# Two layer norms in a row, the second derived from the first one's variance, in a graph-network and mixture-of-experts kernel

## The chip, the cores and the metric

The kernel runs on one core of a Trainium2 chip. The metric is the device time of one execution in microseconds, smaller being better; the time given is the median of three runs. A core has a matrix engine (PE; its weight loads are PEld), a vector engine (DVE), a scalar engine (ACT), GpSimd (POOL, which here issues every indirect DMA) and SyncE (SP), each with its own instruction stream that runs strictly in order, and semaphores between them. A name with q (PEq, ACTq, POOLq) is the sequencer of that engine.

## What is computed

```python
def _layernorm(x, eps=1e-05):
    m = mean(x); v = var(x)
    return (x - m) / sqrt(v + eps)

def gnn(h):                       # 12500 rows of 256, 200000 edges
    agg = segment_sum(h[src], dst)
    z = (1.0 + eps) * h + agg
    z = relu(z @ W1 + b1) @ W2 + b2
    ln = layernorm(z + h) * gamma + beta
    return relu(ln)

def ffn(x):                       # 8 experts, the best 2 of each row
    xn = layernorm(x) * gamma + beta
    logits = xn @ Wr + br
    w = softmax(top_2(logits))
    return sum of w[e] * (gelu(xn @ W1[e] + b1[e]) @ W2[e] + b2[e])

x = x + gnn(_layernorm(x))
x = x + ffn(_layernorm(x))        # ffn begins with a norm of its own
```

So the rows that go to the experts are normed twice in a row, by the outer `_layernorm` and by the norm inside `ffn`, with nothing between them.

## The kernel before, in words

A first stage norms all rows and writes them to a table in DRAM. The second stage, nearly all of the time, goes over 25 steps of 512 rows (4 windows of 128 rows each). Its code per engine is `first_step`, `body(b, s)` for b from 1 to 23 (20 of them in a loop of two), `last_body` and the rest of `tail`. A body has 32 slots; each engine runs through `for n in range(SLOTS)` and issues in slot n what the function lists for n, so the order on every engine is written out by hand. Body b mixes four kinds of work.

- **Edges.** POOL gathers source rows from the table in batches of four indirect DMAs (`gather_batch`, L631) into a ring of eight batches. DVE makes a 128x512 matrix of ones and zeros for each batch (`onehots`, L1378), after it has read the window's numbers and made a shifted iota (`open_window`, L1388). PE multiplies the two and sums a window in PSUM (`sum_edges`, L798): it waits for the one-hot at L794, and for a gathered batch inside `sum_new`; the first batch of each window is one that already lay in the ring. A window takes 3 to 18 batches, more in the later steps.
- **The graph network** of 512 rows: `add_z`, `turn_z`, `gnn1`, `gnn2`, `residual`.
- **The norms.** `moments` takes mean and variance (L1446, L1450), `deviations_1` and `deviations_2` make 1/sqrt(v + eps) by Newton steps on 128x4 values (L58 to L79) and the shift (L1462), and ACT's `apply` (L1136) scales and shifts the 512 rows. There are three of these in a chain: the norm of `r`, then gamma, beta, relu and the residual x give `y` (L1482); the outer norm of `y` into `t`; the FFN's norm of `t` into `rows`. Then `affine_rows` on DVE (L1496, L1498) applies the FFN's gamma and beta. `store_y` (L1207) writes `y` to the output on ACT's queue.
- **Routing and experts.** `turn_x` (L878) and `route` (L889) make the logits; `top_two`, `choose`, `rank_rows` and `places` find each row's expert and its place. POOL waits for the places (`wait_places`, L653), sends the rows there with eight indirect DMAs (`send`, L637) and later adds the experts' results to the output (`add_tile`, L647). In between, each body from 3 on runs eight expert tiles of 128 rows through PE, ACT and DVE (`turn_tile`, `high_tile`, `low_tile`, `expert_in` L925, `gelu` L1164, `rest_of_gelu` L1621, `expert_out` L942, `scale_out` L1177). Bodies 1 and 2 prepare the experts' weights instead (`prepare`).

POOL's order is counted in batches: `serve(0)` of a step, which begins with one `add_tile` and then `wait_places`, stands two batches behind the last batch of the step's third window (`APART`). PE runs `route` in slot 1 of the next body, behind `sum_edges` of exactly that window in slot 0. `wait_places` runs 25 times; in this text wait b is the one that ends in body b, and body b is counted from the end of wait b to the end of wait b + 1.

The slots that the change touches, before: DVE runs `moments(y)` in slot 18, `deviations_1` and `deviations_2` in 19 and 20, `second_moments` in 23, the deviations again in 24 and 25, `affine_rows` in 27, `onehots(4b+5)` in 28, `add_z(0)` in 29, and in 31 `pick_tiles`, `add_z(1)` and `onehots(4b+6)`. ACT runs `apply(t, y)` and `store_y` in 22 and `apply(rows, t)` in 27, behind `rows_are_sent(b)`, a wait for all sends of the earlier steps. The last two tiles of a body stand beside this: `rest_of_gelu(6)` and `low_tile(7)` in slot 22 of DVE, `rest_of_gelu(7)` in 25, `expert_out(7)` in slot 29 of PE, one slot before `sum_edges(4b+5)`.

Of the kernel before, what the change touches and what calls it, by code (L numbers as in the profile page):

```python
# [28 lines left out]
EPS = 1e-5  # L29
# [22 lines left out]
assert FLUSH % NT == 0 and (TAIL + 1) * P > 2 * P * WPS + E * (P - 1)  # L52


def rsqrt_seed(dve, chain, y, var, tmp):

    ve, hv, a = tmp
    dve.tensor_scalar(ve, var, EPS, None, ALU.add).then_inc(chain, 1)  # L58
    dve.wait_ge(chain, 1)
    dve.sem_inc(chain, -1)  # L60
    dve.tensor_scalar(hv, ve, -0.5, None, ALU.mult)
    dve.tensor_scalar(a.bitcast(I32), ve.bitcast(I32), 1, None, ALU.logical_shift_right).then_inc(chain, 1)
    dve.wait_ge(chain, 1)
    dve.sem_inc(chain, -1)
    dve.tensor_scalar(y.bitcast(I32), a.bitcast(I32), -1.0, RSQRT_SEED, ALU.mult, ALU.add).then_inc(chain, 1)
    dve.wait_ge(chain, 1)
    dve.sem_inc(chain, -1)
    newton(dve, chain, y, tmp)
# [15 lines left out]
def gnn_moe_kernel(nc, x, src_cols, dst_cols, dst_rows, gW1, gb1, gW2, gb2, geps, ggamma, gbeta,  # L84
# [3 lines left out]
    with ExitStack() as ctx:  # L88
# [38 lines left out]
        chain = sem("chain")  # L127
# [948 lines left out]
        def _(act):  # L1076
# [54 lines left out]
            def apply(dst, v, ready):  # L1131

                act.wait_ge(dev_ready, 1)
                act.sem_inc(dev_ready, -1)
                for i in range(WPS):
                    ins = act.activation(dst[:, i, 0:D], v[:, i, :], ACT.Identity, bias=small[:, 4, i:i + 1],  # L1136
                                         scale=small[:, 3, i:i + 1])
                ins.then_inc(ready, 1)
# [102 lines left out]
            def first_step():  # L1241
# [16 lines left out]
                norm_x(1, 1, 0)  # L1258
                y_is_free()
                apply(t, r, applied)  # L1260
                apply(t, y, applied)
                apply(rows, t, scaled)
                store_y(0)
                copy_xT(0, mA, mA_free)
                copy_xT(1, mB, mB_free)

            def body(b, s):
                for n in range(SLOTS):
# [21 lines left out]
                        y_is_free()  # L1290
                    if n == 15:
                        apply(t, r, applied)
                    if n == 22:
                        apply(t, y, applied)
                        store_y(b)
                    if n == 27:
                        rows_are_sent(b)
                        apply(rows, t, scaled)
                    if n == 31:
                        copy_xT(0, mA, mA_free)  # L1300
                        copy_xT(1, mB, mB_free)
# [26 lines left out]
            def last_body():  # L1328
# [16 lines left out]
                relu_a(1, mB, mB_free)  # L1345
                y_is_free()
                apply(t, r, applied)
                apply(t, y, applied)
                store_y(b)
                apply(rows, t, scaled)  # L1350
                copy_xT(0, mA, mA_free)
                copy_xT(1, mB, mB_free)

# [11 lines left out]
        def _(dve):  # L1365
# [87 lines left out]

            tmp = [small[:, n, 0:WPS] for n in range(3)]

            def deviations_1():
                rsqrt_seed(dve, chain, rstd, bmv[:, :, 1], tmp)

            def deviations_2():
                newton(dve, chain, rstd, tmp)  # L1460
# [17 lines left out]
            def add_x(s):  # L1478
# [5 lines left out]
                settle()  # L1484
                dve.sem_inc(xw_free, 1)
                dve.sem_inc(y_done, 1)

            def second_moments():
                dve.wait_ge(applied, 1)
                dve.sem_inc(applied, -1)  # L1490
                moments(t)

            def affine_rows():
                dve.wait_ge(scaled, 1)
# [173 lines left out]
            def first_step():  # L1668
# [31 lines left out]
                ln_beta()  # L1700
                add_x(0)
                moments(y)
                deviations_1()
                deviations_2()
                second_moments()
                deviations_1()
                deviations_2()
                add_z(0)
                add_z(1)
# [3 lines left out]
            def body(b, s):  # L1713
                for n in range(SLOTS):
# [31 lines left out]
                    if n == 18:  # L1746
                        moments(y)
                    if n == 19:
                        deviations_1()
                    if n == 20:  # L1750
                        deviations_2()
                    if n == 23:
                        second_moments()
                    if n == 24:
                        deviations_1()
                    if n == 25:
                        deviations_2()
                    if n == 27:
                        affine_rows()
                    if n == 31 and not (isinstance(b, int) and b + 1 < FFN_FROM):  # L1760
                        pick_tiles(NT, True)
# [22 lines left out]
            def last_body():  # L1784
# [26 lines left out]
                ln_beta()  # L1811
                add_x(0)
                moments(y)
                deviations_1()
                deviations_2()
                second_moments()
                deviations_1()
                deviations_2()
                affine_rows()

# [42 lines left out]
```

## Time and profile before

| | |
|---|---|
| median of 3 runs | 3410.24 us (3402.22 to 3416.93) |
| profiled execution | 3409.51 us, span 3407.2 us |
| busy share of the span | POOL 64%, PE 58%, DVE 44%, PEld 37%, ACT 29% |
| granted TensorE clock, mean | 0.798 of full speed |
| POOL's gathers (L631) | 1568, 1565.1 us busy |
| POOL's sends (L637) and adds (L647) | 200 and 215, 202.1 and 359.6 us busy |

The share of an engine is its busy time by the span. Between two indirect DMAs POOL shows 0.30 us that is not counted as busy. No engine is busy all the time, so the time has to be read from who waits for whom in each body.

### The profile page before, as it was taken

What the parts mean: (1) busy time and instruction counts of PE and PEld (TensorE: products, weight loads), DVE (VectorE), ACT (ScalarE), POOL (GpSimd) and SP (SyncE); (2) the same over time, 40 slices, a digit from 0 to 9 for tenths busy, and PEclk for the clock granted to TensorE, in tenths of its full rate; (3) what the DMA queues carried; (4) which work ended last, traced back from release to release, by engine and by line L of the source; (5) the groups of instructions that cost most, each with busy time, mean ns of one, the idle gap of its engine ahead of it and who ended that gap; (6) DMA issues with size and microseconds to landing.
All of it is one profiled execution on the core that took longest, in us unless ns stands there. A gap on an engine that the chain in (4) does not pass through costs nothing. (4 is left out here: it accounts for less than half of the span.)

```text
span 3407.2 us, 69778 instructions
## 1 busy us (share of the span) xinstructions
PE 1976.7 (58%) x12257; PEld 1253.5 (37%) x12258; DVE 1484.5 (44%) x4657; ACT 1000.8 (29%) x2493; POOL 2180.3 (64%) x2013
## 2 busy tenths in 40 slices
PE   0144366666666676666665666565556364468726
PEld 0022244444444444434443444343333141245414
DVE  6745555454455544454444544442515142122231
ACT  5312233333333332333322332231212030024213
POOL 3465436655566765667667777777777777777622
PEclk9976688888878887888887888786868585579858
DMA  7534324433344443444444444444444343445422
GB/s 242 178 117 127 112 72 99 100 82 95 96 102 99 109 100 91 104 107 116 101 101 112 116 108 114 115 114 110 124 99 124 96 116 108 115 117 115 84 57 33
DMA packets 275740, 368.42 MB, mean 108 GB/s; under 512 B 99227, under 2 KB 215835, under 8 KB 275103
## 3 DMA queue, kind: packets, MB, share of 16 engines
q0 software_dynamic: 115824, 261.68, 30.6%
q10 hardware_dynamic: 71134, 66.90, 6.8%
q1 hardware_dynamic: 88144, 33.36, 3.8%
q14 instruction: 485, 3.97, 0.4%
q8 instruction: 153, 2.51, 0.3%
HBM read 273.96 MB, written 87.82 MB: 106 GB/s over the span
## 5 line engine op out<-in xcount | busy, mean ns | idle before, releaser
L631 POOL DMA_INDIRECT ring<-normed_rows,idx_now x1568 | 1565.1, 998 | 547.1 <-issue 430.0
L798 PE MATMUL psum<-ring,onehot 128*128 x1968 | 658.2, 479 | 827.2 <-PEq L794 804.0
L798 PEld LDWEIGHTS psum<-ring,onehot 128*128 x1968 | 214.2, 109 | 1214.3 <-issue 1124.6
L925 PE MATMUL psum<-xhi,w1hi 128*128 128x128 f16 x1720 | 416.5, 251 | 177.1 <-PEq L919 174.3
L647 POOL DMA_INDIRECT out<-ys,node x215 | 359.6, 1673 | 220.6 <-POOLq L646 148.2
L1164 ACT ACTIVATE g<-psum,fb1s 128x128 f32<-128x128 f32 x860 | 245.2, 368 | 831.8 <-ACTq L1162 827.1
L637 POOL DMA_INDIRECT routed_rows<-rows,pos x200 | 202.1, 1011 | 373.7 <-POOLq L653 320.4
L925 PE MATMUL psum<-xlo,w1hi 128*128 128x128 f16 x1720 | 409.0, 247 | 0.0
L925 PE MATMUL psum<-xhi,w1lo 128*128 128x128 f16 x1720 | 406.6, 245 | 1.2
L1378 DVE TENSOR_TENSOR onehot<-iota_k,dst_f 128x512 f32 x492 | 341.2, 695 | 140.8 <-DVEq L1375 132.2
L1621 DVE TENSOR_TENSOR hid_lo<-g,hid_hi 128x512 f16<-128x512 f32 x215 | 149.3, 694 | 425.9 <-DVEq L1620 418.1
L925 PEld LDWEIGHTS psum<-xhi,w1hi 128*128 x1720 | 189.8, 110 | 244.1 <-issue 223.2
L942 PE MATMUL psum<-w2hi,hid_hi 128*128 x860 | 249.3, 290 | 6.8 <-PEq L938 5.7
L942 PE MATMUL psum<-w2lo,hid_hi 128*128 x860 | 247.6, 288 | 0.0
L942 PE MATMUL psum<-w2hi,hid_lo 128*128 x860 | 246.2, 286 | 0.0
L1616 DVE TENSOR_TENSOR xlo<-psum,xhi 128x256 f16<-128x256 f32 x215 | 90.3, 420 | 349.8 <-DVEq L1615 349.5
L1156 ACT ACTIVATE xhi<-psum 128x256 f16<-128x256 f32 x215 | 81.2, 378 | 435.8 <-ACTq L1155 435.3
L1437 DVE TENSOR_TENSOR r<-r,psum 128x512 f32<-128x512 f32 x50 | 34.3, 687 | 390.7 <-DVEq L1436 390.7
L925 PEld LDWEIGHTS psum<-xhi,w1lo 128*128 x1720 | 188.9, 110 | 17.6 <-issue 8.1
L925 PEld LDWEIGHTS psum<-xlo,w1hi 128*128 x1720 | 191.9, 112 | 0.0
L855 PE MATMUL psum<-zT,gW1s 128*128 128x256 f32 x400 | 154.8, 553 | 7.2 <-PEq L852 7.2
L1177 ACT ACTIVATE ys<-psum,tile_in 128x256 f32<-128x256 f32 x215 | 100.8, 469 | 168.6 <-ACTq L1176 163.7
(204 smaller groups left out, 2689.8 us busy)
## 6 DMA issues: line engine op xcount, KB each, us to landing
tile_in<-routed_rows ACTq DMA_DIRECT2D x215, 136.0 KB, 2.3
ring<-normed_rows,idx_now POOLq DMA_INDIRECT x1568
xin<-in_x SPq DMA_DIRECT2D x10, 1280.0 KB, 8.7
normed_rows<-pair SPq DMA_DIRECT2D x10, 1280.0 KB
xw<-in_x ACTq DMA_DIRECT2D x25, 512.0 KB, 3.9
out<-y ACTq DMA_DIRECT2D x25, 512.0 KB
ys<-in_ffn_W ACTq DMA_DIRECT2D x16, 512.0 KB, 3.9
idx_now<-in_src_cols SPq DMA_DIRECT2D x398, 2.0 KB
```

The source lines that it names most:

```text
L631: pool.indirect_dma_start(ring[:, (g * U + j) * 2 * D:(g * U + j + 1) * 2 * D], None, table, bass.IndirectOffsetOnAxis(ap=idx_now[:, g, j: ...
L637: pool.indirect_dma_start(xs, bass.IndirectOffsetOnAxis(ap=pos[:, j, i:i + 1], axis=0), rows[:, i, :], None).then_inc(done, 16)
L647: pool.indirect_dma_start(out, bass.IndirectOffsetOnAxis(ap=node[:, q:q + 1], axis=0), ys[:, q, :], None, compute_op=ALU.add).then_inc(add ...
L798: ins = pe.matmul(agg(bank), onehot[:, bass.ds(at + j * P, P)], ring[:, bass.ds(row + j * 2 * D, 2 * D)], start=start and j == 0, stop=False)
L855: ins = pe.matmul(bank[:, j * D:(j + 1) * D], gW1s[:, k, j * P:(j + 1) * P], zT[:, k, :], start=(k == 0), stop=(k == KD - 1))
L925: ins = pe.matmul(f1(m)[:, c * P:(c + 1) * P], w[:, bass.ds(here, P)], v[:, k * P:(k + 1) * P], start=(n == 0), stop=(n == 3 * KD - 1))
L942: ins = pe.matmul(f2, v[m % 2][:, k * P:(k + 1) * P], w[:, bass.ds(here, D)], start=False, stop=(k == KH - 1 and v is hid_lo))
L1164: ins = act.activation(g32[m % 2][:, c * P:(c + 1) * P], f1(m)[:, c * P:(c + 1) * P], ACT.Gelu, bias=fb1s[:, bass.ds(at + c, 1)], scale=1. ...
L1177: act.activation(ys[:, m % NT, :], f2, ACT.Copy, scale=tile_flat[:, bass.ds(gate, 1)])
L1378: dve.tensor_tensor(onehot[:, bass.ds(to, U * P)].rearrange("p (t e) -> p t e", t=U), iota_k[:, half, :].unsqueeze(1).broadcast_to([P, U, P]),
L1616: dve.tensor_tensor(xlo[:], xsT, xhi[:], ALU.subtract).then_inc(xlo_ready, 1)
L1621: dve.tensor_tensor(hid_lo[m % 2][:], g32[m % 2][:], hid_hi[m % 2][:], ALU.subtract).then_inc(lo_ready, 1)
```

## The change

The mean of a normed row is 0 and its variance is v / (v + eps), where v is the variance of `y`. The two norms in a row are thus one with the factor 1/sqrt(v (1 + eps) + eps^2) and the first one's mean. The change computes this factor from the first variance. It drops `apply(t, y)` on ACT and `second_moments` with its two deviations on DVE, in every step; `apply(rows, y)` takes the place of `apply(t, y)` in slot 22, `affine_rows` moves from slot 27 to 23, `store_y` from 22 to 19, and `rows_are_sent` from 27 to 22.

```diff
-def rsqrt_seed(dve, chain, y, var, tmp):
+def rsqrt_seed(dve, chain, y, var, tmp, scale=1.0, shift=EPS):
     ve, hv, a = tmp
-    dve.tensor_scalar(ve, var, EPS, None, ALU.add).then_inc(chain, 1)
+    dve.tensor_scalar(ve, var, scale, shift, ALU.mult, ALU.add).then_inc(chain, 1)
...
@@ ACT, first_step and last_body
                 apply(t, r, applied)
-                apply(t, y, applied)
-                apply(rows, t, scaled)
                 store_y(0)
+                apply(rows, y, scaled)
...
@@ ACT, body
+                    if n == 19:
+                        store_y(b)
                     if n == 22:
-                        apply(t, y, applied)
-                        store_y(b)
-                    if n == 27:
                         rows_are_sent(b)
-                        apply(rows, t, scaled)
+                        apply(rows, y, scaled)
...
-            def deviations_1():
-                rsqrt_seed(dve, chain, rstd, bmv[:, :, 1], tmp)
+            def deviations_1(scale=1.0, shift=EPS):
+                rsqrt_seed(dve, chain, rstd, bmv[:, :, 1], tmp, scale, shift)
...
@@ DVE, first_step and last_body
                 moments(y)
-                deviations_1()
-                deviations_2()
-                second_moments()
-                deviations_1()
+                deviations_1(1.0 + EPS, EPS * EPS)
                 deviations_2()
...
@@ DVE, body
                     if n == 19:
-                        deviations_1()
+                        deviations_1(1.0 + EPS, EPS * EPS)
                     if n == 20:
                         deviations_2()
                     if n == 23:
-                        second_moments()
-                    if n == 24:
-                        deviations_1()
-                    if n == 25:
-                        deviations_2()
-                    if n == 27:
                         affine_rows()
```

The changed kernel's lines have other numbers (L1613 is L1621 of before, L1488 is L1496, L1375 is L1378). `hid_lo` is written by `rest_of_gelu`, `xhi` by `high_tile`, `ys` by `scale_out`; `bstats<-t` is `second_moments`.

DVE in a body of the loop, slots 23 to 25, before:

```order
L1446 BN_STATS bstats<-t 128x6 x4
L1450 BN_AGGR bmv<-bstats 128x2 x4
L58 TENSOR_SCALAR small<-bmv 128x4
L61 TENSOR_SCALAR small<-small 128x4
L62 TENSOR_SCALAR small<-small 128x4
L65 TENSOR_SCALAR small<-small 128x4
L73 TENSOR_TENSOR small<-small 128x4
L76 TENSOR_TENSOR small<-small 128x4
L79 SCALAR_TENSOR_TENSOR small<-small 128x4
L1621 TENSOR_TENSOR hid_lo<-g_1,hid_hi 128x512
```

and now:

```order
L1488 TENSOR_TENSOR rows<-rows,fgB 128x4x256
L1490 TENSOR_TENSOR rows<-rows,fbB 128x4x256
L1613 TENSOR_TENSOR hid_lo<-g_1,hid_hi 128x512
L1397 REGISTER_ALU
L1403 COMPARE_AND_BRANCH
L1391 UNCONDITIONAL_BRANCH
L1373 ISA
L1375 TENSOR_TENSOR onehot<-iota_k,dst_f 128x512
```

The second moments and their first deviations are gone from ahead of the last tile's `hid_lo`, and `affine_rows` stands there.

DVE in the same body, slots 26 to 28, up to the next window's iota, before:

```order
L1396 ISA
L1394 COMPARE_AND_BRANCH
L1406 UNCONDITIONAL_BRANCH
L1496 TENSOR_TENSOR rows<-rows,fgB 128x4x256
L1498 TENSOR_TENSOR rows<-rows,fbB 128x4x256
L1386 ISA
L1386 TENSOR_LOAD held_row
L1387 REGISTER_ALU
L1387 TENSOR_LOAD new_row
L1388 REGISTER_ALU
L1388 TENSOR_SCALAR iota_k<-iota,base 128x128
```

and now:

```order
L1393 ISA
L1391 COMPARE_AND_BRANCH
L1403 UNCONDITIONAL_BRANCH
L1383 ISA
L1383 TENSOR_LOAD held_row
L1384 REGISTER_ALU
L1384 TENSOR_LOAD new_row
L1385 REGISTER_ALU
L1385 TENSOR_SCALAR iota_k<-iota,base 128x128
```

The window that PE sums next is opened with no norm work ahead of it.

ACT in the same body, from `high_tile(7)` in slot 22 on, before:

```order
L1156 ACTIVATE xhi<-psum 128x256
L1136 ACTIVATE t<-y,small 128x256 x4
L1207 ISA
L1207 DMA out<-y 128x4x256
L1177 ISA
L1177 ACTIVATE ys<-psum,tile_in 128x256
```

and now:

```order
L1156 ACTIVATE xhi<-psum 128x256
L1146 REGISTER_ALU
L1136 ACTIVATE rows<-y,small 128x256 x4
L1177 ISA
L1177 ACTIVATE ys<-psum,tile_in 128x256
```

`rows` is made where `t` was, behind the wait for the sends (L1146), and the store's issue stands three slots further up, between `high_tile(6)` and `scale_out(4)`.

## Rows read from the trace of the kernel before

**Rows 1.** The page, busy time and share of each engine, whole span.
```profile
PE 1976.7 (58%) x12257; PEld 1253.5 (37%) x12258; DVE 1484.5 (44%) x4657; ACT 1000.8 (29%) x2493; POOL 2180.3 (64%) x2013
```

**Rows 2.** Waits of POOL, 505 to 1850 us: total us, times, longest us.
```profile
POOL routed_rows L637 <- POOLq L653: 238.3, 14, 47.2
```

**Rows 3.** Waits of POOL, 1850 to 2960 us.
```profile
POOL routed_rows L637 <- POOLq L653: 17.7, 7, 4.4
```

**Rows 4.** Timeline of POOL around waits 14, 17 and 22: start, us; in brackets idle before.
```profile
1510.62 1.63 POOL L647 DMA_INDIRECT out<-ys,node  x1 [0.30 <-issue]
1521.88 0.99 POOL L637 DMA_INDIRECT routed_rows<-rows,pos  x1 [9.63 <-POOLq L653]
...
1845.88 0.99 POOL L637 DMA_INDIRECT routed_rows<-rows,pos  x1 [6.87 <-POOLq L653]
...
2487.50 0.99 POOL L637 DMA_INDIRECT routed_rows<-rows,pos  x1 [2.95 <-POOLq L653]
```

**Rows 5.** Timeline of PE at the end of body 13.
```profile
1488.40 0.27 PE L942 MATMUL psum<-w2hi,hid_lo 128*128 x1
...
1495.74 4.43 PE L798 MATMUL psum<-ring,onehot 128*128 x12 [7.06 <-PEq L794]
...
1506.81 6.29 PE L798 MATMUL psum<-ring,onehot 128*128 x16 [3.64 <-PEq L794]
...
1513.35 1.92 PE L889 MATMUL psum<-fWrs,xT 128*128 128x8 f32 x16
```

**Rows 6.** Timeline of DVE in the same stretch.
```profile
1482.00 1.41 DVE L1446 BATCH_NORM_STATS2 bstats<-t 128x6 f32<-128x256 f32 x4 [1.20 <-DVEq L1490]
...
1486.21 0.69 DVE L1621 TENSOR_TENSOR hid_lo<-g,hid_hi 128x512 f16<-128x512 f32 x1 [0.26 <-DVEq L1620]
...
1488.67 0.16 DVE L1462 SCALAR_TENSOR_TENSOR small<-bmv,small 128x4 f32<-128x4 f32 x1
1491.16 1.22 DVE L1496 TENSOR_TENSOR rows<-rows,fgB 128x1024 f32<-128x1024 f32 x1 [2.33 <-DVEq L1495]
...
1494.06 0.28 DVE L1388 TENSOR_SCALAR iota_k<-iota,base 128x128 f32<-128x128 f16 x1
...
1505.12 0.29 DVE L1388 TENSOR_SCALAR iota_k<-iota,base 128x128 f32<-128x128 f16 x1 [0.56 <-issue]
```

**Rows 7.** Timeline of ACT in the same stretch.
```profile
1479.79 2.06 ACT L1136 ACTIVATE t<-y,small 128x256 f32<-128x256 f32 x4
...
1488.94 2.07 ACT L1136 ACTIVATE rows<-t,small 128x256 f32<-128x256 f32 x4 [2.60 <-ACTq L1134]
```

**Rows 8.** Timeline of PE, the same place in bodies 4 and 17.
```profile
582.01 2.31 PE L798 MATMUL psum<-ring,onehot 128*128 x5 [6.68 <-PEq L794]
...
1928.40 3.92 PE L798 MATMUL psum<-ring,onehot 128*128 x9 [7.12 <-PEq L794]
```

**Rows 9.** Timeline of ACT: first step, body 1, last body.
```profile
218.58 2.07 ACT L1136 ACTIVATE t<-y,small 128x256 f32<-128x256 f32 x4 [11.07 <-ACTq L1134]
227.00 0.60 ACT L1136 ACTIVATE rows<-t,small 128x256 f32<-128x256 f32 x1 [6.36 <-ACTq L1134]
...
290.66 0.60 ACT L1136 ACTIVATE t<-y,small 128x256 f32<-128x256 f32 x1 [4.78 <-ACTq L1134]
...
299.04 1.09 ACT L1136 ACTIVATE rows<-t,small 128x256 f32<-128x256 f32 x2 [5.36 <-ACTq L1134]
...
3256.67 0.60 ACT L1136 ACTIVATE t<-y,small 128x256 f32<-128x256 f32 x1 [11.09 <-ACTq L1134]
...
3265.05 1.09 ACT L1136 ACTIVATE rows<-t,small 128x256 f32<-128x256 f32 x2 [6.31 <-ACTq L1134]
```

**Rows 10.** Timelines of POOL and ACT in body 4: the eighth send, and slot 22.
```profile
552.17 0.98 POOL L637 DMA_INDIRECT routed_rows<-rows,pos  x1 [0.30 <-issue]
...
566.12 2.06 ACT L1136 ACTIVATE t<-y,small 128x256 f32<-128x256 f32 x4
```

**Rows 11.** The page, DMA issues: count, KB each, us from issue to landing.
```profile
xw<-in_x ACTq DMA_DIRECT2D x25, 512.0 KB, 3.9
```

More of the change, by code:

```diff
@@ L1347, in last_body @@
                 apply(t, r, applied)
-                apply(t, y, applied)
                 store_y(b)
-                apply(rows, t, scaled)
+                apply(rows, y, scaled)
                 copy_xT(0, mA, mA_free)
@@ L1486, in add_x @@
                 dve.sem_inc(y_done, 1)
[L1488 to L1491, printed above, removed]
             def affine_rows():
@@ L1813, in last_body @@
                 moments(y)
[L1814 to L1817, printed above, removed]
+                deviations_1(1.0 + EPS, EPS * EPS)
                 deviations_2()
```

## The prediction, made before the changed kernel was run

> **What bounds the kernel now.** I read the page first, for the share of each engine. POOL is the busiest with 64% and PE follows with 58% [rows 1], so nothing runs all the time and the shares alone decide nothing. Next came the waits of POOL, by stretch. Each body holds one wait for the routing places (L653). In bodies 3 to 16 it lasts 238.3 us over 14 waits, in bodies 17 to 23 only 17.7 us over seven [rows 2, 3]. The longest of those seven, 4.4 us, belongs to body 17, and the other six average (17.7 - 4.4) / 6 = 2.2 us. So there are two regimes: up to body 16 POOL stands still in every body until somebody else has routed the rows, and from body 18 on, where windows have more batches, POOL hardly waits and sets the pace itself. I take 2.2 us as the floor of this wait, the part that the way from the last gather to the places costs even when POOL is the bound.
>
> Who is late in the first regime is seen in the timelines of PE, DVE and ACT at the end of body 13. PE ends the last expert tile at 1488.67 (1488.40 and 0.27), and then stands idle for 7.06 us, until 1495.74, with the next window in front of it [rows 5]. That wait is at L794, for the one-hot, and the window's first batch already lies in the ring, so no gather is missing. DVE shows why: the second norm's moments begin at 1482.00, its last deviation at 1488.67, then DVE waits 2.33 us for ACT's `rows`, applies gamma and beta from 1491.16, and only at 1494.06 opens the window [rows 6]. ACT makes `rows` at 1488.94, 9.15 us after it made `t` at 1479.79 [rows 7]. The same gap of PE is 6.68 us in body 4 and 7.12 us in body 17, the first and the last of 14 bodies [rows 8]; all of them lie between 6.5 and 7.2. Behind the gap the chain runs without slack to the places: the window's sum, the transposes, DVE's `pick_tiles` and the next iota at 1505.12, PE's next window at 1506.81, the route at 1513.35, POOL at 1521.88 [rows 4 to 6]. So the bound of bodies 3 to 16 is a chain over four engines, and the second norm stands in it.
>
> **The change, part by part.** The sum is made against the profiled execution, 3409.51 us with a span of 3407.2; the median of the three runs is 0.7 us above it.
>
> *Bodies 3 to 15.* `rows` is now made where `t` was, at about 1479.8, and `affine_rows` runs on DVE from 1482.0, in the place of the moments, for 2.9 us (1494.06 less 1491.16). `hid_lo(7)` still waits for ACT's gelu and comes at 1486.2 or up to 0.9 us sooner. Then the next window follows at once, its iota at 1486.9 at the latest where it was at 1494.06: 7.2 us sooner, with the 0.9 it is 8.1. PE cannot start that window before its own tile ends, which gives back its whole gap, 7.06 us. The DVE work from this iota to the next (1494.06 to 1505.12) is unchanged and moves with it. So a body gains 6.5 (the smallest gap) to 8.1 us. What is late next is POOL: wait 14 is 9.63 us [rows 4], none of the thirteen is shorter by more than 0.01, and it can shrink by 9.6 - 2.2 = 7.4. I take 7.4, between the two ends: 13 x 7.4 = 96.2 us. The ends are 13 x 6.5 = 85 and, as two bodies stop at 7.4, 11 x 8.1 + 2 x 7.4 = 104.
>
> *Bodies 16 and 17.* Their waits, 6.87 and 4.4 us [rows 3, 4], allow 4.7 and 2.2. Sum 6.9 us.
>
> *Bodies 18 to 23.* Nothing: here the norm is hidden by POOL's gathers, and the wait is at its floor (2.95 us at wait 22 [rows 4]). If the floor gives too, at most 1 us each, 6 in all.
>
> *First step and last body.* No tiles and no gathers stand beside the norms there, so the removed part is read as the distance between the two applies: 227.00 - 218.58 = 8.4 and 3265.05 - 3256.67 = 8.4 us [rows 9]. All of it is on the path: 16.8 us.
>
> *Bodies 1 and 2.* The same distance is 299.04 - 290.66 = 8.4 us [rows 9], but weight pieces are loaded, split and freed beside it, one every four slots, and may keep some of it. The bounds are 0 and 8.4 each; I take 7.5, near the upper one, since each engine stands in the norm's wait there (5.36 us ahead of `rows`). Sum 15 us.
>
> *What is moved.* The store of `y` now costs ACT its issue three slots earlier, ahead of `scale_out(4)`, whose result is not waited for soon; I cost it at nothing. The wait for the sends moves up to slot 22. The eighth send of body 4 is issued by 553.2 (552.17 and 0.98), and ACT comes to slot 22 at 566.12 [rows 10]: 13 us of room, the smallest of all bodies. Nothing too. The scale in the seed rides on an instruction that was there. The dropped moments, deviations and apply have no further user.
>
> Sum: 96.2 + 6.9 + 16.8 + 15 = 134.9 us, so 3409.5 - 134.9 = 3274.6, say **3275 us**. By the ends of its terms (85 + 4 + 16.8 + 0 = 106, and 104 + 7 + 16.8 + 16.8 + 6 = 151) the forecast alone reaches from 3259 to 3304.
>
> **The rivals.**
>
> *POOL is the bound everywhere.* It has the highest share of all engines [rows 1], and the change touches none of its instructions. Then the waits of rows 2 would turn into others on POOL, for free ring slots or landings, and only the first step, bodies 1 and 2 and the last body gain: 3409.5 - 16.8 - 15 = 3378 us. Bodies 18 to 23 do behave so. Against it: 238.3 us of standing still in 14 bodies, in which POOL lacks nothing but the places. The Trainium skill, page "Perfetto Trace Analysis", section "Identifying the Most-Contended Engine", states the rule behind this rival: the engine with the highest occupancy is the bottleneck and is to be improved first. By that rule the sum would be 32 us, by the waits it is 135; the trace agrees with the rule only from body 18 on.
>
> *The store collides.* The 512 KB of `y` now go out beside the last sends and adds and the loads of two tiles. A transfer of that size takes 3.9 us to land [rows 11]. If all of it lies on the tiles' path, a body keeps 7.4 - 3.9 = 3.5: 13 x 3.5 = 45.5 in place of 96.2, and 3325 us. Against it: the same store lay in the same tile stretch before, 7 us later.
>
> *Slower: ACT stands in slot 22.* If the sends land after ACT gets there, ACT waits, and behind it `scale_out(5)` and `gelu(7)`, so that PE and DVE lack the last tile; each microsecond goes into the body. It begins to cost where the eighth send comes 13 us later than now, and eats the gain at some 20 us. With 3 us beyond the gain in bodies 3 to 23 it would be 21 x 3 = 63 lost against 32 won outside: 3441 us. POOL's sends hang on the end of the same wait from which ACT's slots are counted, so both move together and the room stays.
>
> *It changes nothing*, because another wait of the same length stands at the same place, for one a `tab_free` or a ring slot that the gap hid. Only the last body's serial 8.4 us would remain: 3401 us, inside what cannot be told.
>
> **How the numbers follow.** The forecast gets 0.78, the colliding store 0.10, POOL everywhere 0.07, no effect 0.03, slower 0.02. A measurement of this kernel can tell about 0.5%, 17 us, from no change. The first three are faster by more than that: 0.95; same 0.03; slower 0.02. The range takes the forecast's own ends, with 9 us more below for what the removed work may give back beside the chain, and reaches up to the store's case: 3250 to 3325.
>
> **What would show it.** Right: the idle time of PE ahead of the one-hot wait behind the last tile falls from 7 to under 1 us; the L653 waits of bodies 3 to 16 fall from 238 to about 238 - 96 - 5 = 137 us, those of bodies 18 to 23 stay; bodies 18 to 23 keep their length; `rows` stands directly behind `high_tile(7)`. Wrong: waits at L653 that stay near 238 us (another engine is late), a wait of ACT ahead of `rows` in slot 22 (the sends), longer tile loads around the store, or POOL waits at L629 that grow by what L653 loses.

## The result, and the profile after

The changed kernel takes **3292.79 us** (median of 4 runs, 3286.87 to 3297.93) against 3412.51 us for the kernel before on the same chip; the ratio is 0.9653, with a 95% interval of 0.9624 to 0.9681. That is 3.5% faster, 120 us. The forecast was 3275 us, 18 us lower, with a range of 3250 to 3325. The profiled execution took 3297.93 us with a span of 3296.2, which is 111.0 us less than the span of before.

The page's first part, after (busy time, share and instructions of each engine):

```profile
PE 1963.0 (60%) x12257; PEld 1256.6 (38%) x12258; DVE 1395.2 (42%) x4107; ACT 953.4 (29%) x2393; POOL 2188.4 (66%) x2013
```

Beside [rows 1], DVE lost 550 instructions and 89 us, ACT 100 instructions and 47 us. POOL does what it did, in less time, so its share went up. The kernel gained 111.0 us, more than either of the relieved engines was busy less (though less than the two together), so the gain can't be read from busy times; it has to be read from the waits.

The waits of POOL in bodies 3 to 16 and 17 to 23, after (us in total, times, longest):

```profile
POOL routed_rows L637 <- POOLq L653: 150.0, 14, 40.2
...
POOL routed_rows L637 <- POOLq L653: 17.1, 7, 2.6
```

The fourteen waits for the places fell from 238.3 to 150.0 us [rows 2], the seven later ones stayed [rows 3].

The timelines of PE and DVE at the end of body 13, after (start, us; in brackets the idle time before and what ended it):

```profile
1413.44 0.27 PE L942 MATMUL psum<-w2hi,hid_lo 128*128 x1
1414.02 1.03 PE L798 MATMUL psum<-ring,onehot 128*128 x4 [0.31 <-PEq L794]
...
1420.38 1.07 PE L878 MATMUL psum<-ident,rows 128*128 128x128 f32 x8
1425.45 6.45 PE L798 MATMUL psum<-ring,onehot 128*128 x16 [4.00 <-PEq L794]
```

```profile
1403.90 0.16 DVE L1459 SCALAR_TENSOR_TENSOR small<-bmv,small 128x4 f32<-128x4 f32 x1
...
1407.13 1.29 DVE L1488 TENSOR_TENSOR rows<-rows,fgB 128x1024 f32<-128x1024 f32 x1 [1.21 <-DVEq L1487]
1408.56 1.23 DVE L1490 TENSOR_TENSOR rows<-rows,fbB 128x1024 f32<-128x1024 f32 x1
1410.59 0.69 DVE L1613 TENSOR_TENSOR hid_lo<-g,hid_hi 128x512 f16<-128x512 f32 x1 [0.80 <-DVEq L1612]
1411.93 0.28 DVE L1385 TENSOR_SCALAR iota_k<-iota,base 128x128 f32<-128x128 f16 x1 [0.65 <-issue]
...
1423.77 0.29 DVE L1385 TENSOR_SCALAR iota_k<-iota,base 128x128 f32<-128x128 f16 x1 [0.56 <-issue]
```

The 7.06 us of PE behind the last tile [rows 5] are now 0.31 us. DVE has gamma and beta of `rows` done before the last `hid_lo` comes, and opens the next window at once; before, it came to that window 7.85 us after `hid_lo` [rows 6], now 1.34 us after it. The gap that is left, 4.00 us ahead of the window of the next body, is the one that [rows 5] shows as 3.64. Counted in the same way in each of the bodies 3 to 15, the gap behind the last tile shrank by 6.2 to 6.8 us, 85.3 us together, and 0.30 to 0.35 us of it stay.

Where the time came from, by stretch (us, from the end of one wait for the places to the end of another):

| stretch | before | after | gained | forecast |
|---|---|---|---|---|
| start to wait 1 (first stage, first step) | 245.4 | 245.5 | -0.1 | 8.4 |
| bodies 1, 2 | 169.4 | 156.6 | 12.8 | 15 |
| bodies 3 to 15 | 1317.1 | 1233.8 | 83.3 | 96.2 |
| bodies 16, 17 | 224.5 | 217.8 | 6.7 | 6.9 |
| bodies 18 to 23 | 996.0 | 998.2 | -2.2 | 0 |
| last body | 330.0 | 320.2 | 9.8 | 8.4 |
| tail | 124.8 | 124.1 | 0.7 | 0 |

Two rows miss by more than 3 us: the start, and bodies 3 to 15.

### The profile page after: what moved, and what is told of

It reads as the page before. It is cut to its first block and busy times, and to the rows that moved or that the text cites. A ratio compares the mean times of both kernels' runs of the same rounds, so it can differ in the third digit from the quotient of the medians.

```text
span 3296.2 us, 68728 instructions
## 1 busy us (share of the span) xinstructions
PE 1963.0 (60%) x12257; PEld 1256.6 (38%) x12258; DVE 1395.2 (42%) x4107; ACT 953.4 (29%) x2393; POOL 2188.4 (66%) x2013
## 3 DMA queue, kind: packets, MB, share of 16 engines
q0 software_dynamic: 115824, 261.68, 31.9%
## 5 line engine op out<-in xcount | busy, mean ns | idle before, releaser
L798 PE MATMUL psum<-ring,onehot 128*128 x1968 | 636.9, 462 | 742.4 <-PEq L794 719.1
L1375 DVE TENSOR_TENSOR onehot<-iota_k,dst_f 128x512 f32 x492 | 341.0, 694 | 154.4 <-DVEq L1372 144.7
L1613 DVE TENSOR_TENSOR hid_lo<-g,hid_hi 128x512 f16<-128x512 f32 x215 | 149.1, 694 | 430.7 <-DVEq L1612 429.6
L1608 DVE TENSOR_TENSOR xlo<-psum,xhi 128x256 f16<-128x256 f32 x215 | 90.5, 421 | 399.9 <-DVEq L1607 397.2
L855 PE MATMUL psum<-zT,gW1s 128*128 128x256 f32 x400 | 164.0, 581 | 7.3 <-PEq L852 7.3
```

The costliest lines, as they stand in the source:

```text
L798: ins = pe.matmul(agg(bank), onehot[:, bass.ds(at + j * P, P)], ring[:, bass.ds(row + j * 2 * D, 2 * D)], start=start and j == 0, stop=False)
L855: ins = pe.matmul(bank[:, j * D:(j + 1) * D], gW1s[:, k, j * P:(j + 1) * P], zT[:, k, :], start=(k == 0), stop=(k == KD - 1))
L1375: dve.tensor_tensor(onehot[:, bass.ds(to, U * P)].rearrange("p (t e) -> p t e", t=U), iota_k[:, half, :].unsqueeze(1).broadcast_to([P, U, P]),
L1608: dve.tensor_tensor(xlo[:], xsT, xhi[:], ALU.subtract).then_inc(xlo_ready, 1)
L1613: dve.tensor_tensor(hid_lo[m % 2][:], g32[m % 2][:], hid_hi[m % 2][:], ALU.subtract).then_inc(lo_ready, 1)
```

## The experiments

The theory: in bodies 3 to 16 a chain of DVE, ACT and PE sets the time, and what counts in it is when DVE comes to the windows. The rivals: that removed work is gain wherever it stood; that PE's gap is the thing itself; that POOL is the bound.

**The merge without the new places.**

```diff
-                    if n == 19:
+                    if n == 22:
                         store_y(b)
-                    if n == 22:
+                    if n == 27:
                         rows_are_sent(b)
                         apply(rows, y, scaled)
...
-                    if n == 23:
+                    if n == 27:
                         affine_rows()
```

> The two norms merged as in the change, but every remaining step of it at its old place: the store of y in slot 22, the wait for the sends and rows in slot 27, gamma and beta in slot 27. Theory (a serial chain over DVE, ACT and PE bounds bodies 3 to 16): ACT now makes rows behind scale_out(6), some 2.4 us sooner than the kernel before did, so PE's gap behind the last tile falls from 7.1 to about 4.6 us and a body gains 2.4 us: 13 x 2.4 = 31, with 2.4 + 2.2 for bodies 16 and 17, 17 for the first step and the last body and 13 for bodies 1 and 2 about 66 us, near 3346 us. Rival (the gain is the removed work itself, wherever the rest stands): as fast as the change, near 3293 us. Rival (nothing but the places matters): no faster than the kernel before outside the first three steps and the last body, 3382 us.

Measured 3350.48 us, ratio 0.9812 (0.9792 to 0.9832): 63 us gained, 66 expected. Bodies 3 to 15 take 1289.1 us, 28.0 less than before, 2.2 per body where 2.4 was expected. PE and ACT of that kernel, end of body 13:

```profile
1455.90 0.27 PE L942 MATMUL psum<-w2hi,hid_lo 128*128 x1
1460.82 3.19 PE L798 MATMUL psum<-ring,onehot 128*128 x8 [4.65 <-PEq L794]
...
1454.41 2.08 ACT L1136 ACTIVATE rows<-y,small 128x256 f32<-128x256 f32 x4 [0.47 <-ACTq L1134]
```

With all the work removed, PE's gap is still 4.65 us, because `rows` stands behind two steps of tiles on ACT, and DVE waits 2.90 us for it before it can go on to the window. About half of the change's gain, 57 of 120 us, is thus not in the removed work but in where `rows` went once there was no chain ahead of it.

**PE's gap filled, both norms kept.** The first form put the opening of the window ahead of the last part of the window before:

```diff
+                    if n == 26:
+                        open_window(4 * b + 5, 1)
+                        onehots_part(1, 3, True)
                     if n == 27:
                         affine_rows()
...
-                        onehots(4 * b + 5, 1)
+                        onehots_part(1, None, False)
```

> The kernel before with both norms, but DVE opens the window behind the last tile (its iota and four one-hots) in slot 26, ahead of gamma and beta of rows. Theory (DVE's serial order up to the window after that is what counts, PE's gap is only where it shows): DVE fills its wait of 2.3 us for rows and nothing else is saved, so a body gains 2.3 us although PE's gap falls from 7 to about 2 us: 13 x 2.3 + 2.3 + 2.2 = 34 us, near 3378 us. Rival (PE's gap is the bound): five of its seven us come back in each of 13 bodies, 65 us and more, near 3345 us. Rival (POOL is the bound): no change, 3412 us.

Measured 3383.42 us, ratio 0.9915 (0.9894 to 0.9935). This form compares a part of that window's one-hots with the numbers of the wrong window, and makes them all ahead of gamma and beta, so the next one is the one to read. It has the two added lines in slot 27:

> The kernel before with both norms, but DVE opens the window behind the last tile (its iota and four one-hots) in slot 27, directly ahead of gamma and beta of rows and behind the last part of the window before it. In e2_window_first the opening stood ahead of that last part, so that later one-hots were compared with the numbers of the wrong window, and all of them were made ahead of gamma and beta; here none is. Theory (DVE's serial order up to the window after that is what counts, PE's gap is only where it shows): DVE fills its wait of 2.3 us for rows and saves nothing else, 13 x 2.3 + 2.3 + 2.2 = 34 us, near 3378 us. Rival (PE's gap is the bound): five of its seven us come back in each of 13 bodies, near 3345 us. Rival (POOL is the bound): no change, 3412 us.

Measured 3386.89 us, ratio 0.9918 (0.9901 to 0.9935): 28 to 30 us gained, 34 expected by the theory, 65 and more by PE's gap. PE and DVE of that kernel, end of body 13:

```profile
1477.17 0.27 PE L942 MATMUL psum<-w2hi,hid_lo 128*128 x1
1480.79 1.29 PE L798 MATMUL psum<-ring,onehot 128*128 x4 [3.35 <-PEq L794]
...
1494.28 2.31 PE L798 MATMUL psum<-ring,onehot 128*128 x5 [6.07 <-PEq L794]
```

```profile
1477.67 0.16 DVE L1462 SCALAR_TENSOR_TENSOR small<-bmv,small 128x4 f32<-128x4 f32 x1
1479.01 0.39 DVE L1388 TENSOR_SCALAR iota_k<-iota,base 128x128 f32<-128x128 f16 x1 [1.17 <-issue]
...
1482.89 1.22 DVE L1496 TENSOR_TENSOR rows<-rows,fgB 128x1024 f32<-128x1024 f32 x1
```

The gap behind the tile fell by 3.7 us, from 7.06 to 3.35, but the next one, ahead of the window after that, grew from 3.64 [rows 5] to 6.07. Over the bodies 3 to 15 the first gap gave 48.2 us and the second took 28.0 of them back; the bodies gained 23.9 us together, 1.8 each on average, which is near the 2.3 us that DVE had to save of its wait. A gap of PE that is closed without taking work off DVE comes back in large part at the next wait for DVE.

**Work given back to DVE, with no step of ACT in it.**

```diff
                     if n == 28:
+                        moments(y)
+                        moments(y)
                         onehots(4 * b + 5, 1)
```

> The change with two more moments of y (2.1 us each, their results are those already there) on DVE in slot 28, directly ahead of the window behind the last tile: DVE work that has no ACT step in it and that nothing waits for. Theory (DVE's serial order ahead of the next window bounds the bodies that wait at L653): 4.2 us come back in each of the bodies 3 to 15, 55 us, with up to 8 more in the bodies 1, 2 and 16 to 18, near 3350 us, and PE's gap behind the last tile is about 4.5 us. Rival (it was the wait for ACT, or POOL is the bound by now): under 10 us, at most 3303 us.

Measured 3353.36 us, ratio 0.9815 (0.9792 to 0.9837): 60 us slower than the change, with 55 to 63 expected. Bodies 3 to 15 take 1280.7 us, 46.9 more than in the change (3.6 each, of 4.2 us of work), bodies 1 and 2 take 9.4 more, bodies 18 to 23 together 3.9 more. Nothing waits for these moments, and yet most of their time shows in the bodies that wait for the places (0.4 to 5.6 us, by body). PE's gap of that kernel:

```profile
1457.12 0.27 PE L942 MATMUL psum<-w2hi,hid_lo 128*128 x1
1461.66 3.22 PE L798 MATMUL psum<-ring,onehot 128*128 x8 [4.27 <-PEq L794]
```

These three together say what the change's 83.3 us in bodies 3 to 15 are: DVE's serial order up to the two windows at the end of a body, with the wait for ACT's `rows` that stands in it. POOL as the bound is refuted for them, and so is the bare gap of PE.

**The store in its old order.** In the change with `store_y(b)` behind `apply(rows, y, scaled)` in slot 22:

> The change with the store of y behind rows in slot 22 in place of slot 19. Theory: the store's place is worth nothing, within 0.3% of the change, 3283 to 3303 us, and rows comes some 0.1 us sooner. Rival (the earlier store collides with sends, adds and tile loads and keeps a part of the gain): up to 3 us in each of the bodies 3 to 15 come back, down to 3255 us.

Measured 3291.9 us, ratio 0.9634 (0.9611 to 0.9657), beside 0.9653 for the change: no difference. The rival of the colliding store, 0.10 in the prediction, has nothing to explain.

**One step further along the chain.**

```diff
-            return 1 if m == 0 else 3 * m + 1
+            return 2 if m == 0 else 3 * m + 1
...
-                    if n == 31 and not (isinstance(b, int) and b + 1 < FFN_FROM):
-                        pick_tiles(NT, True)
...
                     if n == 31:
+                        open_window(4 * b + 6, 0)
+                        onehots_part(0, 3, True)
+                        if not (isinstance(b, int) and b + 1 < FFN_FROM):
+                            pick_tiles(NT, True)
                         add_z(1)
-                        onehots(4 * b + 6, 0)
+                        onehots_part(0, None, False)
```

> The change, and one step further along the same chain: DVE opens the window of the next body (its iota and four one-hots) ahead of pick_tiles in place of behind it, and tile 0 is turned in slot 2 in place of slot 1, so that route does not wait for its load. In the change PE stands idle for some 5 us between the two windows, and then sums the second one at half clock. Theory (the chain to the places still bounds the bodies whose wait at L653 is over its floor of 1.8 us): each of the bodies 3 to 15 gains the smaller of 5 us and its wait less the floor, about 47 us, and up to 8 us where the clock stays up; near 3245 us, not under 3230. Rival (POOL bounds by now): within 0.5% of the change, 3276 to 3309 us. Rival (pick_tiles, now some 4 us later, makes the tiles late): slower than the change, 3300 to 3340 us.

Measured 3260.91 us (3256.04 to 3265.18), ratio 0.9548 (0.9528 to 0.9569): 1.1% faster than the change, 32 us where 47 were expected, and the fastest kernel of this study. Bodies 3 to 15 take 1201.9 us, 31.9 less than in the change; in bodies 16 and 17 5 us are lost again. The end of body 13, and that of body 14, on PE:

```profile
1379.14 1.06 PE L878 MATMUL psum<-ident,rows 128*128 128x128 f32 x8
1380.25 1.03 PE L798 MATMUL psum<-ring,onehot 128*128 x4
...
1477.66 1.07 PE L878 MATMUL psum<-ident,rows 128*128 128x128 f32 x8
1482.67 6.57 PE L798 MATMUL psum<-ring,onehot 128*128 x16 [3.94 <-PEq L794]
```

In odd bodies the window now follows without a gap. In even bodies it does not, although DVE had made its first one-hot by 1476.3 us: there the engines pass the end of the loop over pairs of bodies, and PE stands 3.94 us. Of these, 3.58 are one instruction of PE's sequencer, the branch at the loop's end (L597), from 1477.95 to 1481.53. In this kernel it takes (count; shortest, median and longest in ns):

```profile
L597 PEldq COMPARE_BRANCH  x10: 83/3575/4173, 548.5 to 2480.8; - x10
```

Nine of the ten take 3.4 us or more; the 0.08 us is the last, behind which the loop is not repeated. In the change the branch takes 3.7 to 4.4 us when the loop is repeated, but there it costs little: in body 14 it ends 0.2 us after the one-hot is made.

The five odd bodies from 3 to 11 gained 2.9 to 5.1 us, body 13 nothing and body 15 lost 1.5. The waits at their ends were down to 4.2 and 3.0 us in the change, so POOL is close there: the window that begins sooner takes 9.1 and 10.1 us instead of 6.4 and 6.0, and in body 13 PE stands 2.85 us ahead of its last batch, until the gathered rows have landed (the wait at L809 ends at 1386.84). Of the even bodies 4, 6 and 8 gained 4.5, 5.9 and 3.1 us, although their gap stays (4.2, 4.0 and 3.9): they begin at a granted clock of 0.92 to 0.95 where the change has 0.78, on which the next experiment has more. So 13.5 of the 32 us don't come from a gap that closed at their ends; they go with the clock, for which the expectation had allowed 8 at most. Bodies 10, 12 and 14 lost 0.9, 0.6 and 0.1.

**The clock at the start of bodies 4, 6 and 8, and the late first stage.** Those three bodies gained 3.4, 3.0 and 4.6 us, the other ten of bodies 3 to 15 on average 7.2. The change was traced again, the kernel before too, and a version of the change in which the first stage's seed has one operation, as before:

```diff
+    if scale == 1.0:
+        dve.tensor_scalar(ve, var, shift, None, ALU.add).then_inc(chain, 1)
+    else:
         dve.tensor_scalar(ve, var, scale, shift, ALU.mult, ALU.add).then_inc(chain, 1)
```

> The change once more, unaltered, for its trace: bodies 4, 6 and 8 gained 3.4, 3.0 and 4.6 us where the others gained about 7, and at their start TensorE ran at half clock where the kernel before had it at full. If the change sets this (by what TensorE did just before), the same three bodies show it again, within 0.5 us. If it is chance from run to run, other bodies show it or none does. The first stage, which the change doesn't touch, ended 6.7 us later in the traced execution of the change than in that of the kernel before: by chance, then it differs by some us here too; otherwise it ends within 1 us of the same place.

> The change, but in the first stage, which shares the seed of the root, the seed adds EPS alone as before (one operation in that instruction, not two); only the merged norm has the scale. In all four traces of kernels with the merged norm so far the third pass of the first stage is 4.9 us late: DVE's shift (L312, 0.18 us elsewhere) takes 5.04 us beside POOL's subtraction of 5.02 us, which starts within 0.01 us of it; in the two traces without the merged norm it takes 0.18 us. Theory (the second operation in the seed moves DVE by some ns and so decides who comes first): shift takes 0.18 us here and PE's first transposes of the second stage stand near 125 to 127 us, about 5 us sooner than in the change (130.4 to 132.0). Rival (the length or place of the program decides, or chance): 5 us late as before.

> The kernel before once more, unaltered, for its trace. Shift (L312) beside POOL's subtraction took 0.18 us in its first trace and in one variant of it (e2_window_first), 5.04 us in the other variant (e2b_window_first) and in all of the change's kind, with the old seed too. If chance decides who comes first, it may take 5.04 us here, and PE's first transposes of the second stage stand near 131 us; if the program's layout decides, 0.18 us and 125 to 126 us. The idle stretch of PE behind the last tile is 6.5 to 7.2 us again in bodies 4 to 17 in any case, and bodies 3 to 15 take within 1% of 1305.4 us together, the sum of their lengths in the first trace.

The single times are 3291.27, 3285.73 and 3408.78 us. The bodies 3 to 15 of the kernel before take 1316.1 us in its second trace and 1317.1 in its first (the 1305.4 in the expectation was added up wrongly), and PE's gap is 6.7 to 7.1 us again but for one of 5.5 in body 8. First the clock. PE in the first 12 us of bodies 4, 6 and 8, in the change and in the version with the old seed (window, us, PE busy, granted clock as a share of full speed, DMA share, GB/s):

```profile
491.80:503.80 12.00, 10.14 (x70) 0.78 0.39 94
679.50:691.50 12.00, 10.14 (x69) 0.78 0.39 92
870.70:882.70 12.00, 10.15 (x70) 0.78 0.37 93
```

```profile
488.60:500.60 12.00, 10.13 (x76) 0.95 0.39 94
674.30:686.30 12.00, 10.27 (x73) 0.87 0.38 92
862.30:874.30 12.00, 10.35 (x74) 0.88 0.37 93
```

At 0.78 the tile work at the start of a body runs at the lower of the two levels (1.2 GHz) for a longer part. The bodies take 90.9, 94.0 and 91.7 us in the first, and 89.4, 91.5 and 89.0 in the second. The repeated trace of the change has 0.78 in all three and 90.5, 95.1 and 91.6 us. The kernel before has 0.87 to 0.98 in the six starts of these bodies in its two traces. Body 9 goes the other way: granted 0.95 in the change's first trace it takes 89.0 us, at 0.78 in the repeat 91.7; the kernel before begins it at 0.78 in both traces. So a start at 0.78 goes with 1.1 to 3.6 us more, and 6.7 of the 11.2 us that the three bodies lack come and go with it; between 0.87 and 0.98 the kernel before shows no difference (body 6: 96.9 and 97.1 us). The three bodies were expected to show it whenever the change sets it; with the old seed they did not, so it is not fixed by the merged norm. What decides it was not found, and no run set the clock at that place by itself.

Then the first stage. It ends at 125.30 us in the trace of before (PE's first transposes behind it), at 132.00 in the change's and at 130.72 in its repeat. DVE and POOL in its third pass, before:

```profile
45.55 0.18 DVE L312 SCALAR_TENSOR_TENSOR shift<-mv,small 128x20 f32 x1
...
45.55 5.08 POOL L233 TENSOR_TENSOR pair<-h,pair 128x2560 f16<-128x2560 f32 x1 [3.01 <-POOLq L232]
```

And in the change:

```profile
47.38 5.04 DVE L312 SCALAR_TENSOR_TENSOR shift<-mv,small 128x20 f32 x1
...
47.37 5.02 POOL L233 TENSOR_TENSOR pair<-h,pair 128x2560 f16<-128x2560 f32 x1 [3.01 <-POOLq L232]
```

The instruction on DVE, 0.18 us long, takes 5.04 us here, where POOL's subtraction starts 0.01 us ahead of it, and ACT and POOL, which wait for it, are 4.9 us late from there on. The kernel before has 0.18 us in both of its traces (125.30 and 125.74), the change 5.04 and 5.05. The seed does not decide it: with one operation the row is 5.03 us and the transposes stand at 131.11. Nor does the merge, since the kernel with both norms and the window first shows 5.04 in its second form and 0.18 in its first. Both programs that were traced twice did the same again, so something that each program fixes is likelier than chance, though two repeats don't settle it; what it is stays open. In the first pass DVE waits another 1.8 us longer for a load in this execution of the change (0.5 in the repeat).

**PE kept busy between the two windows.**

```diff
                         turn_x(1, mB, mB_free)
+                        if not prepares(b):
+                            for i in range(10):
+                                pe.matmul(f1(0), ones16[:], w1hi[:, 0:4 * P], start=True, stop=True)
```

> The change with ten matmuls of 128 x 512 on PE behind turn_x, whose results nobody reads (into a bank of PSUM that the next tile starts anew): they fill the 5 us in which PE stands idle ahead of the next body's window. In the change that window is summed at half clock, and bodies 4, 6 and 8, whose first 12 us were granted 0.78, gained 3 to 4.6 us where the others gained about 7. Theory (the idle stretch lowers the clock, and the clock is what those bodies lack): the window's 16 matmuls take 3.5 to 4.5 us and not 6, bodies that wait over the floor at L653 gain some 2 us, bodies 4, 6 and 8 up to 3 more, together 25 to 35 us: near 3265 us. Rival (the window's pace is set by one-hots and by the gathers, not by the clock): within 0.3% of the change, 3283 to 3303. Rival (the extra matmuls stand in the way of the window or lower the clock later): slower than the change, over 3303.

Measured 3294.59 us, ratio 0.9633 (0.9611 to 0.9656): no difference. The end of body 13, and the granted clock in the gap and in the window behind it:

```profile
1419.67 2.32 PE L1019 MATMUL psum<-w1hi,ones 128*128 128x512 f16 x10
1423.89 1.03 PE L798 MATMUL psum<-ring,onehot 128*128 x4 [1.91 <-PEq L794]
1425.52 4.45 PE L798 MATMUL psum<-ring,onehot 128*128 x12 [0.59 <-DVE onehot L1378]
```

```profile
1418.50:1423.00 4.50, 3.38 (x20) 1.00 0.41 97
1423.00:1430.00 7.00, 5.52 (x17) 0.76 0.70 221
```

And the two windows at the end of body 13 of the change:

```profile
1414.00:1420.20 6.20, 4.16 (x17) 1.00 0.39 110
1425.40:1431.80 6.40, 6.35 (x18) 0.55 0.72 232
```

The extra matmuls ran at full clock and took only 2.3 us of the gap. The window behind them was granted 0.76, not 0.55, but two of its four batches still ran at the lower level (1.2 GHz), with 0.43 us from one matmul to the next, where it is 0.22 at the higher. So this run did not bring the whole window to full clock. That it would not have helped is seen in the first window of the change: at 1.00 throughout, its 16 matmuls take 6.15 us from the first to the last, against 6.45 in the second at 0.55 and 6.1 here. At full clock the batches begin 1.7 us apart with PE idle between them; at the lower one the four matmuls of a batch fill the same 1.71 us. Full clock is worth 0.3 us of such a window, not the 1.5 to 2.5 that the theory of this run needs, and the theory has failed. The rival was right on the time, but not on the cause: the 1.7 us are PE's own control instructions (last section), not one-hots or gathers.

Bodies 6 and 8 began at 0.78 again and took 94.2 and 92.2 us, as in the change. Body 4 began at 0.96 and took 88.4, 2.5 less. That goes with the reading above, but the run did not set the clock there, so it doesn't show the cause.

## Why the prediction was right, and where it was off

- *The bound.* Right: a chain over four engines in bodies 3 to 16, POOL from body 18 on. "PE cannot start that window before its own tile ends, which gives back its whole gap" was borne out (7.06 to 0.31 us), and "the DVE work from this iota to the next is unchanged and moves with it" is the sentence that carries it: the filled gap with both norms kept gave 1.8 us a body, the 4.2 us put back on DVE cost 3.6. In body 13 that work did grow by 0.8 us (11.06 from iota to iota before, 11.84 after).
- *Bodies 3 to 15.* 96.2 forecast, 83.3 measured, just under the lower end of 85. The mis-sized term is "13 x 7.4". The 7.4 was POOL's room, and it is more than PE's gap had to give: the gap shrank by 6.2 to 6.8 us in each body, 85.3 us together, and "gives back its whole gap" is off by the 0.3 us that stay. And one price for all bodies had no term for the clock at the start of a body. In bodies 4, 6 and 8, granted 0.78 there, the tiles ahead of the gap take 2.5 to 3.6 us longer than before; these three gave 11.0 of 22.2 us, and 6.7 of the 11.2 that they lack come and go with the clock, while the rest stays open. The other ten gave 72.3 us of 74. That they come so near to 7.4 each is in part luck: 66.4 of it is the gap, and the rest is time that other parts of the body gained, 1.9 us of it in the tiles of body 9, where it was the kernel before that began at 0.78. The smallest gap, 6.5 us, was no lower bound for the body, only for the gap.
- *The cap by POOL's wait.* 7.4 us was set by the shortest wait, but in the first trace POOL's room did not end the gain: the waits that end bodies 13 to 15 shrank to 4.2, 6.2 and 3.0 us, all above the floor of 2.2, while those of bodies 4 to 7 are still 11.5 to 15.3. The floor was too high as well: in the repeat the waits behind bodies 13 and 15 are 1.8 and 1.7 us. The sum of the fourteen, 150.0, is 13 over the forecast of 137, the size of the miss in the bodies.
- *Bodies 16, 17, and 18 to 23.* 4.4 and 2.4 us for 4.7 and 2.2, and -2.2 for 0; the two traces of before differ by 1.5 us in the latter stretch. The 4 us that the lower end of the sum puts on bodies 16 and 17 are worked out nowhere.
- *First step and last body.* The step that failed. "All of it is on the path: 16.8 us" held for the chain of norms: from the first `apply` to `rows` it took 21.57 us in the first step (205.43 to 227.00) and takes 13.16 (214.12 to 227.28), 8.4 less, and the last body gained 9.8. But the first step began 8.7 us later. 4.9 of them are DVE's instruction beside POOL's, 1.8 a load in the first pass; the other 2.0 came behind the first stage and were not followed. The prediction took a stage whose work the change leaves alone as fixed in time.
- *Bodies 1 and 2.* 12.8 for 15; 1.1 us each stayed behind beyond the 0.9 that were allowed for the weights. What kept them is not shown; in the repeat body 2 alone gained 9.3.
- *What is moved.* Right at nothing: the store's place changes nothing, and ACT goes into `rows` in slot 22 with no wait, at 1404.91 directly behind `high_tile(7)`.

```profile
1404.65 0.37 ACT L1156 ACTIVATE xhi<-psum 128x256 f16<-128x256 f32 x1
1404.91 2.07 ACT L1136 ACTIVATE rows<-y,small 128x256 f32<-128x256 f32 x4
```

- *The rivals.* POOL everywhere (3378) needed L653's waits to turn into others; the waits at L629 and L646 together did not grow (63.5 us before in bodies 3 to 16, 54.9 after). The rule of the Trainium skill that stands behind it (page "Perfetto Trace Analysis", section "Identifying the Most-Contended Engine") names POOL in both kernels, by 64% and 66%; here the trace went with the waits, not with the share. The colliding store, no effect, and ACT behind the sends did not occur.

By the table the miss of the traced execution is 24 us: 8.5 at the start, 2.2 in bodies 1 and 2, 12.9 in bodies 3 to 15, 2.2 in bodies 18 to 23, less 2 elsewhere. The medians miss by less, 18 us.

## What to carry over

When a wait at the end of a chain is the bound, look for the engine whose serial order leads to it, and price a change by how much sooner that engine reaches its next product; a gap on another engine only shows where it was late, and comes back in large part if that order keeps its length. Where work did leave that order, the gap that closed was close to the whole gain: 85.3 us of gap and 83.3 of gain in bodies 3 to 15. Removing work from such a chain paid twice, as what was left could be moved up into the freed place: the removal alone gave 63 us, the new places another 57. And price a stage that the change does not touch as it is in other traces, not as fixed: two instructions on different engines, 0.01 us apart, moved this one by 4.9 us.

## What the runs showed of the hardware

- A DVE instruction with two inputs in SBUF (L312, 0.18 us) took 5.04 us, as long as POOL's `TENSOR_TENSOR` that had started 0.01 us ahead of it. Over the twelve traces it took 5.03 to 5.05 us in the nine where POOL's start was 0.005 to 0.025 us ahead, and 0.18 in the three where it was 0.004 us ahead, at the same time, or 0.002 behind. The Trainium skill, page "SBUF — State Buffer", section "Who interferes with whom", says that a DVE instruction with two SBUF inputs contends with a GpSimd instruction that reads SBUF, and that the order of issue decides which one blocks. The traces agree but for the one with 0.004 us, where DVE was behind and not blocked. POOL's instruction hardly shows the reverse: 5.08 us where DVE was not behind, 5.02 where it was.
- The branch that repeats the loop over bodies took PE's sequencer 3.4 to 4.2 us nine times of nine in the kernel with the next window first, and 0.08 us where the loop ended. PE stood 3.94 us there with its one-hot made 6.4 us before it went on (first one-hot made by 1476.30, first matmul at 1482.67); without a loop's end the same window follows at once. Why a branch takes that long is not shown. The branch of the loop over batches (L807) took 0.24 us at most.
- A window's batches follow each other 1.7 us apart on PE at full clock, though the four matmuls of a batch take 1.03 us; PE of the change, end of body 13, three batches in a row:

```profile
1415.70 1.03 PE L798 MATMUL psum<-ring,onehot 128*128 x4 [0.64 <-DVE onehot L1375]
1417.42 1.03 PE L798 MATMUL psum<-ring,onehot 128*128 x4 [0.68 <-PEq L794]
1419.14 1.03 PE L798 MATMUL psum<-ring,onehot 128*128 x4 [0.69 <-PEq L794]
```

  The idle time is put down to the one-hot, but the one-hots of the last two had been made 1.8 and 2.6 us before. Behind the last weight load of a batch PE's sequencer runs nine control instructions (L803 to L795: register sums, the branch, the waits at L809 and L794 of 0.05 us each), and the next weight load follows 1.23 us after the first of them began.
